# Seven-product units on eight cores: another order of the products, h forms stored by form, and the first two units interleaved

**Profile.** The page is one execution under the profiler, slowest core; times in us unless marked ns, Lnnn a source line. Parts: engine busy times, 40 slices in busy tenths (PEclk is TensorE's granted clock), DMA queues, the critical chain, the costliest instruction groups (busy, mean ns, idle before and its releaser), DMA issues.

```text
span 4069.0 us, 40623 instructions; the slowest of 8 cores (4061.0 to 4069.0 us)
## 1 busy us (share of the span) xinstructions
PE 3623.6 (89%) x16366; PEld 1585.2 (39%) x16368; DVE 1458.9 (36%) x1708; ACT 273.9 (7%) x436; POOL 187.5 (5%) x320
## 2 busy tenths in 40 slices
PE   4899999999999999999999999996999879987998
PEld 1344444444444444444444444442343333433333
DVE  7333333333333333333333333332333333332433
ACT  0111111111111111111111100000000000000000
POOL 1000000000000000000000000000000000000000
PEclk8999999999999999999999999998999999998999
DMA  8566555555555555555555577779777887788775
GB/s 124 82 101 100 96 97 100 95 98 101 101 96 97 91 95 98 101 101 97 96 101 95 97 152 156 158 155 231 161 163 164 195 199 168 163 192 209 170 169 128
DMA packets 144280, 528.25 MB, mean 130 GB/s; under 512 B 8416, under 2 KB 55136, under 8 KB 117984
## 3 DMA queue, kind: packets, MB, share of 16 engines
q0 software_dynamic: 63936, 312.50, 51.8%
q10 hardware_dynamic: 34816, 134.23, 8.8%
q1 hardware_dynamic: 45344, 78.93, 5.9%
HBM read 731.53 MB, written 106.56 MB: 206 GB/s over the span
## 4 chain that ended last, share of the span: by engine, by line
PE 84%; DVE 5%; SPq 4%; DMA 3%; issue 3%; ACT 1%; DVEq 0%; POOL 0%; ACTq 0%; POOLq 0%
PE ps L255 84%; SPq L179 4%; DMA xform<-hfd 2%; ACT zs L570 1%; DVE acc L515 1%; DMA xform<-xf 1%; DVE acc L524 1%; DVE sil L464 1%; DVE zs L464 1%; DMA wraw<-dw 1%; DVE acc L522 0%; DVE xform L381 0%; DVE hf L365 0%; POOL xform L190 0%; DVE xform L388 0%
## 5 line engine op out<-in xcount | busy, mean ns | idle before, releaser
L255 PE MATMUL ps<-xform,wraw 128*128 128x512 f16 x9280 | 2090.1, 381 | 348.7 <-ACT zs L570 78.1
L255 PE MATMUL ps<-xform,wsum 128*128 128x512 f16 x6960 | 1568.4, 382 | 59.8 <-DMA xform<-hfd 37.5
L255 PEld LDWEIGHTS ps<-xform,wraw 128*128 128x128 f16 x9280 | 889.3, 98 | 1525.6 <-issue 510.1
L255 PEld LDWEIGHTS ps<-xform,wsum 128*128 128x128 f16 x6960 | 684.2, 98 | 896.2 <-issue 87.2
L322 DVE TENSOR_TENSOR wsum<-wraw 128x2048 f16<-128x2048 f16 (+2 forms) x150 | 177.9, 1186 | 194.6 <-PE ps L255 194.1
L332 DVE TENSOR_TENSOR wsum<-wsum,wraw 128x2048 f16<-128x2048 f16 (+2 forms) x150 | 177.8, 1186 | 93.9 <-PE ps L255 93.9
L327 DVE TENSOR_TENSOR wraw<-wraw 128x2048 f16<-128x2048 f16 (+2 forms) x150 | 177.4, 1183 | 0.0
L337 DVE TENSOR_TENSOR wsum<-wraw,wsum 128x2048 f16<-128x2048 f16 (+2 forms) x150 | 177.0, 1180 | 0.0
L475 DVE TENSOR_TENSOR sil<-ps,zs 128x512 f32<-128x512 f32 x43 | 29.8, 692 | 318.0 <-PE ps L255 318.0
L206 POOL DMA_DIRECT2D wraw<-dw x96 | 67.4, 702 | 1209.9 <-PE ps L255 1183.2
L448 DVE TENSOR_TENSOR zs<-ps,zs 128x512 f32<-128x512 f32 x43 | 29.8, 692 | 218.6 <-PE ps L255 218.6
(11 more groups left out here) (59 smaller groups left out, 769.8 us busy)
## 6 DMA issues: line engine op xcount, KB each, us to landing
wraw<-gp POOLq DMA_DIRECT2D x86, 1024.0 KB, 9.7
wraw<-up POOLq DMA_DIRECT2D x86, 1024.0 KB, 9.5
wraw<-dw POOLq DMA_DIRECT2D x64, 896.0 KB, 11.1
yac<-acc ACTq DMA_DIRECT2D x48, 1024.0 KB, 9.7
acc<-yac ACTq DMA_DIRECT2D x48, 1024.0 KB, 9.4
hfd<-hf SPq DMA_DIRECT2D x43, 896.0 KB, 4.7
wraw<-wt POOLq DMA_DIRECT2D x32, 1024.0 KB, 11.0
wraw<-dw POOLq DMA_DIRECT2D x32, 960.0 KB, 12.2
```

The source lines that it names most:

```text
L255: i = t.matmul(out, lhs(k), xg(f, k, 1), start=(start and k == 0), stop=(k == n - 1), skip_group_check=True)
```

**Starting point.**

| | before |
|---|---|
| median of 3 runs | 4072.79 us (4067.82 to 4245.76) |
| the profiled execution's time | 4070.54 us |
| its span on the slowest core | 4069.0 us |
| TensorE matmul busy | 3623.6 us, 89% |
| VectorE busy | 1458.9 us, 36% |
| ScalarE busy | 273.9 us, 7% |
| packets of the queue of the h forms (q1) | 45344 packets, 78.93 MB |
| weight loads, issue to landing | 9.7 us (gate), 11.1 and 12.2 us (down) |

**Reference program.**

```python
# x: (4, 2048, 4096); D = 4096, I = 11008
xn = _layernorm(x, axis=-1)                            # eps 1e-5
attn = jnp.einsum('bsi,oi->bso', xn, weight) + bias    # weight: 4096 x 4096
gate = jax.nn.silu(jnp.einsum('bsd,od->bso', xn, gate_w) * gate_s)
up   = jnp.einsum('bsd,od->bso', xn, up_w) * up_s      # gate_w, up_w: int32, 11008 x 4096
ffn  = jnp.einsum('bsd,od->bso', gate * up, down_w) * down_s
out  = x + attn + ffn
```

**Modification.** The seven products of a unit, P1, P2, P5, P6, P7, P4, P3 before, are issued as P1, P5, P6, P2, P7, P3, P4. The products of units 0 and 1 are interleaved by a list of their own. The waits count by tables made from these lists. VectorE's and ScalarE's work follows the new order; the sums of the next unit's weights stand behind P2, P7 and P3. Odd units keep their copies in `acc` in place of `zs`, so the first load into `acc` waits for the last form of h. `hfd` is laid out by form, so that a store writes runs of 1 KB and a load reads one run of 14 or 15 KB from each partition's row. The first weight load stands behind all loads of x.

```diff
+ORDER = ("P1", "P5", "P6", "P2", "P7", "P3", "P4")
+FIRST = [(0, "P1"), (0, "P2"), (0, "P5"), (1, "P1"), (1, "P2"), (1, "P5"), (0, "P3"), (0, "P6"),
+         (0, "P7"), (1, "P3"), (1, "P6"), (0, "P4"), (1, "P7"), (1, "P4")]
+MM_ORDER = FIRST + [(u, p) for u in range(2, NU) for p in ORDER]
+MM = {x: n + 1 for n, x in enumerate(MM_ORDER)}
+
+SM = {(u, p): 4 * u + n + 1 for u in range(NU) for n, p in enumerate(("S1", "S3", "S2", "S4"))}
+
+CP_FIRST = [(0, "z1"), (0, "y1"), (1, "z1"), (1, "y1"), (0, "z2"), (1, "z2")]
+CP = {x: n + 1 for n, x in enumerate(
+    CP_FIRST + [(u, p) for u in range(2, NGU) for p in ("z1", "y1", "z2")])}
+AD_FIRST = [(0, "11"), (1, "11"), (0, "22"), (0, "12"), (1, "22"), (1, "12")]
+AD = {x: n + 1 for n, x in enumerate(
+    AD_FIRST + [(u, p) for u in range(2, NGU) for p in ("11", "22", "12")])}
+
+SI = {(j, p): 4 * j + n + 1 for j in range(JH) for n, p in enumerate(("11", "22", "12", "21"))}
+HB = {(j, p): 4 * j + n + 1 for j in range(JH) for n, p in enumerate(("11", "22", "12", "21"))}
+
+EV = {(u, p): 7 * (u - NGU) + n + 1 for u in range(NGU, NU) for n, p in enumerate(ORDER)}
...
-    hfd = nc.dram_tensor("hfd", [JH, 128, 7 * HT], F16, kind="Internal").ap()
+    hfd = nc.dram_tensor("hfd", [7, 128, JH * HT], F16, kind="Internal").ap()
...
-    def zst(i):
-        return zs[:, i * HT:(i + 1) * HT]
+
+    def zst(u, i):
+        return (acc if u % 2 else zs)[:, i * HT:(i + 1) * HT]
...
-                sy.dma_start(hfd[j], hf[:, sl:sl + 7 * HT]).then_inc(s_hst[j % 2], 16)
+                sy.dma_start(
+                    hfd[:, :, j * HT:(j + 1) * HT].rearrange("f p n -> p f n"),
+                    hf[:, sl:sl + 7 * HT].rearrange("p (f n) -> p f n", f=7),
+                ).then_inc(s_hst[j % 2], 16)
             sy.wait_ge(s_hst[0], 16 * ((JH + 1) // 2))
             sy.wait_ge(s_hst[1], 16 * (JH // 2))
             for c in range(len(KC)):
                 ul = U_DN + c * DTP - 1
                 k0, kc = KC0[c], KC[c]
-                for f, i in ((F1, I1), (F2, I2), (F5, I5), (F6, I6), (F7, I7), (F4, I4), (F3, I3)):
-                    sy.wait_ge(s_mm, mm_done(ul, i))
-                    sy.dma_start(
-                        xg(f, 0, kc).rearrange("p (k n) -> p k n", k=kc),
-                        hfd[k0:k0 + kc, :, f * HT:(f + 1) * HT].rearrange("k p n -> p k n"),
-                    ).then_inc(s_hld[f], 16)
+                for f, p in ((F1, "P1"), (F5, "P5"), (F6, "P6"), (F2, "P2"), (F7, "P7"), (F3, "P3"), (F4, "P4")):
+                    sy.wait_ge(s_mm, MM[ul, p])
+                    sy.dma_start(xg(f, 0, kc), hfd[f, :, k0 * HT:(k0 + kc) * HT]).then_inc(s_hld[f], 16)
...
-            w_load(0, 0)
             for gq in range(4):
                 x_load(2, gq)
                 x_load(3, gq)
+            w_load(0, 0)
             w_load(0, 1)
             w_load(1, 0)
             w_load(1, 1)
             for u in range(2, NU):
 
-                g.wait_ge(s_mm, mm_done(u - 2, I2))
-                g.wait_ge(s_sum, sum_done(u - 2, J4))
+                g.wait_ge(s_mm, MM[u - 2, "P2"])
+                g.wait_ge(s_sum, SM[u - 2, "S4"])
                 w_load(u, 0)
 
-                g.wait_ge(s_mm, mm_done(u - 2, I4))
+                g.wait_ge(s_mm, MM[u - 2, "P4"])
                 w_load(u, 1)
...
-            for u in range(NU):
+            for u, p in MM_ORDER:
...
+                if p == "P1":
+                    if 2 <= u < NGU + 2:
+                        t.wait_ge(s_add, AD[u - 2, "12"])
+                        if u % 2 == 0:
+                            t.wait_ge(s_silu, SI[u // 2 - 1, "21"])
+                        else:
+                            t.wait_ge(s_h, HB[u // 2 - 1, "21"])
+                    if u >= NGU + 2:
+                        t.wait_ge(s_ev, EV[u - 2, "P4"])
+                    t.wait_ge(s_top[u % 2], 16 * (u // 2 + 1))
+                    if newx:
+                        t.wait_ge(s_hld[F1], 16 * (c + 1))
+                    product(zb(u), lambda k: quad_k(u, 0, 0, k), F1, True, 1)
+                if p == "P2":
+                    if newx:
+                        t.wait_ge(s_hld[F2], 16 * (c + 1))
+                    product(wb(u), lambda k: quad_k(u, 0, 1, k), F2, True, 3)
+                if p == "P5":
+                    t.wait_ge(s_sum, SM[u, "S1"])
+                    if newx:
+                        t.wait_ge(s_hld[F5], 16 * (c + 1))
+                    product(yb(u), lambda k: wsm_k(0, k), F5, True, 7)
+                if p == "P6":
+                    t.wait_ge(s_sum, SM[u, "S2"])
+                    if u < NGU:
+                        t.wait_ge(s_cp, CP[u, "z1"])
                     else:
+                        t.wait_ge(s_ev, EV[u, "P1"])
+                    if newx:
+                        t.wait_ge(s_hld[F6], 16 * (c + 1))
+                    product(zb(u), lambda k: wsm_k(1, k), F6, False, 13)
+                if p == "P7":
+                    if u < NGU:
+                        t.wait_ge(s_cp, CP[u, "z2"])
+                    else:
+                        t.wait_ge(s_ev, EV[u, "P6"])
+                    if newx:
+                        t.wait_ge(s_hld[F7], 16 * (c + 1))
+                    product(zb(u), lambda k: quad_k(u, 1, 0, k), F7, False)
+                if p == "P3":
+                    t.wait_ge(s_sum, SM[u, "S4"])
+                    if u < NGU:
+                        t.wait_ge(s_cp, CP[u, "y1"])
+                    else:
+                        t.wait_ge(s_ev, EV[u, "P5"])
+                    if newx:
+                        t.wait_ge(s_hld[F3], 16 * (c + 1))
+                    product(yb(u), lambda k: wsm_k(2, k), F3, False, 9)
+                if p == "P4":
+                    if u < NGU:
+                        t.wait_ge(s_add, AD[u, "22"])
+                    else:
+                        t.wait_ge(s_ev, EV[u, "P7"])
+                    if newx:
+                        t.wait_ge(s_hld[F4], 16 * (c + 1))
+                    product(zb(u), lambda k: quad_k(u, 1, 1, k), F4, False, 15)
...
                 v.wait_ge(s_bot[u % 2], 16 * (u // 2 + 1))
+                if u > 0:
+                    v.wait_ge(s_mm, MM[u - 1, "P5"])
                 v.tensor_add(wsm(0, n), quad(u, 1, 0, n), quad(u, 1, 1, n)).then_inc(s_sum, 1)
...
+            def hfs(j, f):
+                o = ((j % 2) * 7 + f) * HT
+                return hf[:, o:o + HT]
+            def add11(u):
+                v.wait_ge(s_mm, MM[u, "P2"])
+                v.wait_ge(s_cp, CP[u, "z1"])
+                v.tensor_add(zst(u, 0) if u % 2 else silt(0), wb(u), zst(u, 0)).then_inc(s_add, 1)
+            def add22(u):
+                v.wait_ge(s_mm, MM[u, "P7"])
+                v.wait_ge(s_cp, CP[u, "y1"])
+                v.tensor_add(zst(u, 1) if u % 2 else silt(3), zb(u), zst(u, 1)).then_inc(s_add, 1)
+            def add12(u):
+                v.wait_ge(s_mm, MM[u, "P3"])
+                v.wait_ge(s_cp, CP[u, "z2"])
+                v.tensor_add(zst(u, 2) if u % 2 else silt(1), yb(u), zst(u, 2)).then_inc(s_add, 1)
+            def hmul(j, b, f, up_block, gate_block):
+                v.wait_ge(s_silu, SI[j, b])
+                v.scalar_tensor_tensor(hfs(j, f), up_block, cu, gate_block, ALU.mult, ALU.mult).then_inc(s_h, 1)
+            def h11(u):
+                if u >= 4:
+                    v.wait_ge(s_hst[u // 2 % 2], 16 * (u // 4))
+                v.wait_ge(s_add, AD[u, "11"])
+                hmul(u // 2, "11", F1, zst(u, 0), silt(0))
...
+            sum2(0)
+            add11(0)
+            sum4(0)
 
             for i in range(2):
                 v.wait_ge(s_xf, 9 + i)
                 v.tensor_sub(xg(F7, 8 * i, 8), xg(F3, 8 * i, 8), xg(F4, 8 * i, 8)).then_inc(s_xf, 1)
-            sum2(0)
+            sum1(1)
 
             for i in range(2):
                 v.wait_ge(s_xf, 11 + i)
                 v.tensor_add(xg(F6, 8 * i, 8), xg(F7, 8 * i, 8), xg(F1, 8 * i, 8)).then_inc(s_xf, 1)
-            sum4(0)
+            add11(1)
 
             for i in range(2):
                 v.wait_ge(s_xf, 13 + i)
                 v.tensor_sub(xg(F4, 8 * i, 8), xg(F2, 8 * i, 8), xg(F6, 8 * i, 8)).then_inc(s_xf, 1)
-
-
             v.wait_ge(s_scl, 7)
-            for u in range(NGU):
+            h11(1)
+            sum3(1)
+            sum2(1)
+            sum4(1)
+            add22(0)
+            add12(0)
...
+            for u in range(1, NGU):
                 j, isup = divmod(u, 2)
+                if u > 1:
+                    add11(u)
+                    if isup:
+                        h11(u)
                 sum1(u + 1)
                 sum3(u + 1)
+                add22(u)
+                if isup:
+                    v.wait_ge(s_add, AD[u, "22"])
+                    hmul(j, "22", F3, zst(u, 1), silt(3))
                 sum2(u + 1)
+                add12(u)
                 if isup:
+                    v.wait_ge(s_add, AD[u, "12"])
+                    hmul(j, "12", F4, zst(u, 2), silt(1))
```

(170 more changed lines are left out.)

**After the run.** The edit saved 8.2% of the run time.

| | before | after |
|---|---|---|
| ratio of the times | 1 | 0.9185, 95% interval 0.9158 to 0.9212 |
| the profiled execution: span of the slowest core | 4069.0 us | 3736.6 us |
| its eight cores | 4061.0 to 4069.0 us | 3731.5 to 3736.6 us |
| TensorE matmul busy | 3623.6 us, 89% | 3580.6 us, 96% |

The change made the kernel 8.2% faster; undisturbed executions took 3737.9 to 3739.5 us, and the forecast was 3750.

What follows compares the result with a forecast made beforehand. The prediction took TensorE to bound the kernel where the change acts. From 4073 us it took 305 (order), 45 (layout) and 10 (interleaving) and added 30 (weight waits): 3743, stated as 3750 us, 8 in 10 between 3700 and 3830.

Steps and rivals of the forecast that it cites:

- The term for the order: In 102 gate, up and attention units and 48 down-projection units, TensorE's waits for evacuations of shared banks go: 305 us saved.
- The term for the layout: At the three reloads of the h forms, long runs shorten issue: about half of TensorE's 93.4 us back, 45 us.
- The term for the interleaving: In the first units, interleaving fills some of the time lost around one formed tile: 10 us saved.
- New waits for weights in the down projection: DMA share rises from 0.77 to 0.84 and weight loads start closer together: some units wait, about 30 us lost.
- The rival, a lower clock: TensorE, busy almost without a break, is granted a mean of 0.90: 390 us more, about 4140 us; slower given 0.02.

**Why the prediction was right.**

**The main cause.** The kernel became 332 us shorter (4069.0 to 3736.6 us on the slowest core), nearly all of it because two products in a row no longer use one PSUM bank. Before, TensorE stopped twice in each of 150 units until ScalarE or VectorE had read the bank; after, a product of another bank runs meanwhile, and steady units have no gap. It is shown by putting one of the two pairs (P7 and P4) back on one bank, with the other engines' order untouched: the cores whose clock was not lowered took 3906 to 3917 us, 172 to 181 us more, and one wait of 1.0 to 1.4 us per unit came back and no other in the steady units. The other pair (P6 and P7) was not put back by itself. With the order and the interleaving alone, and the old layout, such cores took 3744 to 3752 us, so these two carry nearly all of the gain; and since the kernel is 7 us faster still without the interleaving, it is the order.

In the Trainium skill, "Perfetto Trace Analysis", section "Matmuls", independent groups of matmuls are to rotate through the PSUM banks, so that reading one overlaps the next group. The trace agrees: a gate or up unit fell from 26.36 to 24.18 us.

**The term for the order: 305 us forecast, about 340 found.** The mechanism was right and the size 10% low. The forecast took 20.89 us / 96 = 0.218 us for a matmul; that length runs to the end of the last matmul, which lies 0.16 us behind the point where a next one would have started. Without breaks a matmul starts every 0.216 us, and each break costs some 0.16 us beyond the idle time that the waits show (16 matmuls take 3.61 us to their end, and in an unbroken row the next product starts after 3.45). So a gate or up unit lost 26.36 - 24.18 = 2.18 us, an attention unit 26.51 - 24.18 = 2.33, and a unit of the down projection 2.39 or 2.40 (25.06 - 22.67, 23.55 - 21.15). Worked out over all units, 86 x 2.18 + 16 x 2.33 + 32 x 2.40 + 16 x 2.39 = 340 us.

**The term for the layout: 45 us forecast, some 10 to 15 found.** The forecast noted that the DMA engines were 0.92 busy in the reload of the h forms, at the start of each of the three chunks of the down projection, and yet gave half of its 93 us back because the issue would be shorter. That step failed: the bytes, far more than the number of packets, take the time. The issue, which had stood on the chain that ended last with 3.9% of the span, did fall, from 71.5 to 21.9 us for the seven loads of the first reload, but the engines had the same bytes to move: the 13.76 MB of the first reload needed 758 us of engine time in 13552 packets and 696 us in 1008. Over 16 engines and three reloads these 62 us make about 12 us. The layout by itself, in the kernel before, left 80 of the 93 us of waits of one core, and the cores came out about 10 us earlier. With half of the bytes in as many packets the changed kernel took 3653.6 us, 83 us less, and no wait for a form of h was left. The count of waits misleads here: that for the forms fell from 93 to 46 us, but one for the accumulators, whose load now stands beside seven big loads issued within 22 us, took over with 42. Its landing is a second limit: with half of the bytes 10 us of it stay in the first reload. Whether an earlier load of the accumulators would help was not tried.

In the Trainium skill, "DMA: Bandwidth & Descriptors", section "Specifications", transfers need 512 B or more for the line rate, and by that rule runs of 1 KB had nothing to gain. The trace agrees only nearly: 758 us / 13552 = 56 ns for 1 KB is 18 GB/s per engine, and 696 us / 1008 = 0.69 us for 13.7 KB on average is 20.

**The term for the interleaving: 10 us forecast, -7 found.** The sign was wrong. Without the interleaving the four cores whose clock was not lowered took 3726 to 3730 us, where they took 3733 to 3737 with it. Interleaved, P4 of unit 0 comes late, so the weights of unit 2 are loaded late; VectorE waits 19.3 us for them in a sum that stands ahead of a read, and TensorE waits 10 us for that read. The forecast looked at the gaps to fill and not at what the later end of unit 0 would hold up.

**New waits for weights in the down projection: 30 us forecast, none found there.** Units of 22.67 us run without a gap. The forecast let the DMA engines' share rise from 0.77 to 0.84; from 2660 to 2930 us it was 0.76, at 180 GB/s where the kernel before moved 162 at 0.77. Why more bytes took no larger share is open. The denser order cost something in another place: with the old layout under it, the wait for the reloaded forms rose from 89 to 104 us on one core.

**The rival, a lower clock, did not come.** TensorE was busy for every us from 500 to 1500 and was granted 1.00, the level of 2.4 GHz; less was granted only in the stretches with idle time, 0.91 from 2500 to 2600 us, around the first reload.

**The sum.** Forecast: -305 - 45 - 10 + 30 = -330. Found, roughly: -340 for the order, +15 for the reload under it, -11 for the layout, +7 for the interleaving, and -2 for a first product that began at 65.9 instead of 68.1 us: -331, where -332 was measured. That the total came within 1% is in part luck: the order gave 35 us more and the waits for weights cost 30 less than was said, while the layout gave 34 less, the interleaving 17 less and the reload under the denser order cost 15, 65 us against 66.

**What to carry to other kernels.**

Where TensorE waits for a bank to be read, look for another product that can run in between, and size the gain by the distance between starts of units, not by the idle time listed. Before changing the shape of transfers, see whether the engines are already busy: at 0.92, a thirteenth of the packets for the same bytes brought 10 to 15 us of 93, although the queue that issues them stood on the chain that ended last. Before pulling work forward, follow what each delayed product gives free: a prefetch that starts late can stop an engine that works in order, and with it a read that stands behind.

**What the runs showed of the hardware that was not expected.**

A break in the row of matmuls cost about 0.16 us more than the idle time shown: 16 matmuls took 3.61 us to their end before a break, and 3.45 to the next start in a row. And packets of 1 KB and of 13.7 KB moved at nearly the same rate on a busy set of DMA engines, 18 and 20 GB/s each.
